# Byte copies of embedding columns from ready addresses on VectorE (DeepFM, one core)

**Profiler page.** The page is one execution under the profiler, slowest core; times in us unless marked ns, Lnnn a source line. Parts: engine busy times, 40 slices in busy tenths (PEclk is TensorE's granted clock), DMA queues, the critical chain, the costliest instruction groups (busy, mean ns, idle before and its releaser), DMA issues.

```text
span 5974.7 us, 139570 instructions
## 1 busy us (share of the span) xinstructions
PE 4259.8 (71%) x16396; PEld 2604.6 (44%) x16396; DVE 3835.7 (64%) x22820; ACT 1.9 (0%) x3; POOL 4400.0 (74%) x4664
## 2 busy tenths in 40 slices
PE   4776777767777777676777767776777777777777
PEld 3443444444444444444444444444444444444444
DVE  3665676666666666666666666766666666666666
ACT  0000000000000000000000000000000000000000
POOL 7777777777777777777777777777777777777773
PEclk7888898888888888888888888988889888888888
DMA  5222222222222222222222222222222222222220
GB/s 158 30 33 32 31 33 33 33 32 32 33 32 32 32 32 33 33 32 31 32 34 32 32 31 33 33 33 32 31 34 33 32 32 32 32 32 33 32 32 16
DMA packets 228322, 209.47 MB, mean 35 GB/s; under 512 B 130228, under 2 KB 152084, under 8 KB 226772
## 3 DMA queue, kind: packets, MB, share of 16 engines
q0 software_dynamic: 149120, 155.38, 16.9%
q1 hardware_dynamic: 49088, 29.58, 5.5%
q10 hardware_dynamic: 28948, 13.74, 4.2%
HBM read 197.90 MB, written 0.39 MB: 33 GB/s over the span
## 4 chain that ended last, share of the span: by engine, by line
SPq 40%; ACTq 18%; issue 17%; DMA 11%; DVE 8%; PE 4%; DVEq 3%; ACT 0%
SPq L265 30%; ACTq L265 15%; DMA rows<-hw_table 10%; SPq L260 8%; ACTq L260 4%; DVE col_rows L513 3%; DVEq L510 2%; PE h_ps L382 2%; DVE xT L500 1%; DVE q_ps L543 1%; PE y_ps L399 1%; PE x_ps L366 1%; DVE y_ps L580 1%; DVE y_ps L582 1%; PE q_ps L384 0%
## 5 line engine op out<-in xcount | busy, mean ns | idle before, releaser
L328 POOL DMA_INDIRECT rows<-table,index x4660 | 4399.8, 944 | 1499.8 <-issue 1382.6
L382 PE MATMUL h_ps<-w_sb,xT 128*128 128x465 f32 x5120 | 2699.0, 611 | 991.6 <-DVE xT L500 989.9
L513 DVE COPY col_rows<-col_sb 128x1 f32 x16384 | 1931.5, 154 | 1002.1 <-issue 994.1
L384 PEld LDWEIGHTS q_ps<-wt_sb,xT 128*128 128x128 f32 x5120 | 1049.1, 205 | 1159.4 <-issue 1159.4
L382 PEld LDWEIGHTS h_ps<-w_sb,xT 128*128 128x128 f32 x5120 | 856.6, 208 | 1123.0 <-issue 651.7
L384 PE MATMUL q_ps<-wt_sb,xT 128*128 128x128 f32 x5120 | 1040.8, 287 | 0.0
L500 DVE TENSOR_TENSOR xT<-x_ps,gate_sb 128x512 f32<-128x512 f32 (+1 forms) x640 | 425.6, 665 | 855.8 <-PE x_ps L366 639.1
L399 PE MATMUL y_ps<-w_sb,hT 100*128 100x400 f32 x2048 | 841.6, 560 | 18.5 <-DVE hT L597 17.2
L366 PE MATMUL x_ps<-const_sb,rows 128*128 128x128 f32 x2432 | 391.1, 283 | 642.9 <-DMA rows<-hw_table 642.9
L366 PEld LDWEIGHTS x_ps<-const_sb,rows 128*128 128x128 f32 x2432 | 293.5, 146 | 655.1 <-DMA rows<-hw_table 592.7
L399 PEld LDWEIGHTS y_ps<-w_sb,hT 100*128 100x128 f32 x2048 | 418.9, 215 | 307.4 <-issue 92.9
(11 more groups left out here) (78 smaller groups left out, 805.0 us busy)
## 6 DMA issues: line engine op xcount, KB each, us to landing
rows<-hw_table ACTq DMA_DIRECT2D x13056, 0.3 KB
rows<-hw_table SPq DMA_DIRECT2D x13056, 0.3 KB
rows<-table,index POOLq DMA_INDIRECT x4660, 3.4
keys<-col_keys SPq DMA_DIRECT2D x128, 128.0 KB
col_sb<-col_table ACTq DMA_DIRECT2D x1, 6500.0 KB, 35.6
w_sb<-w SPq DMA_DIRECT2D x5, 928.0 KB, 40.0
rx_sb<-rx SPq DMA_DIRECT2D x1, 2457.0 KB, 43.5
col_stage<-col_index SPq DMA_DIRECT2D x128, 0.5 KB
```

Source lines behind the costliest of these rows:

```text
L328: pool.indirect_dma_start(rows[:, slot, f // 2, f % 2 * EW:(f % 2 + 1) * EW], None, table, bass.IndirectOffsetOnAxis(ap=index[:, slot, f:f ...
L382: nc.tensor.matmul(h_ps[slot][:, 0:H2], xT[:, buf, j, :], w1_sb[:, k, :], start=(k == 0), stop=(k == PAIRS - 1))
L384: last = nc.tensor.matmul(q_ps[buf][:, j, :], xT[:, buf, j, :], wt_sb[:, k, :], start=True, stop=True)
L513: last = nc.vector.tensor_copy(col_rows[:, s:s + 1], col_sb[:, bass.ds(at, 1)])
```

**Old kernel.**

- median of 3 runs (lowest to highest): 5979.52 us (5978.73 to 5982.88)
- the profiled execution: 5976.53 us, span 5974.7 us
- PE busy: 4259.8 us (71%)
- DVE busy: 3835.7 us (64%), 22,820 instructions
- GpSimd (POOL) busy: 4400.0 us (74%), and idle 1382.6 us of issue before its gathers
- mean granted TensorE clock: 0.868 of full speed
- L513, the column copies: 16,384, 1931.5 us busy, 154 ns each; idle 1002.1 us before them, 994.1 of it issue

**Reference program.**

```python
idx = x + OFFSETS[None, :]
sv = sigmoid(sparse_var * 15.0); sv = where(sv > 0.001, sv, 0.0)
embed_x = emb_table[idx] * sv
trans = einsum('bfi,foi->bfo', embed_x, Wt) + bt
sum_f = trans.sum(axis=1)
fm = 0.5 * sum(sum_f * sum_f - (trans * trans).sum(axis=1), axis=-1, keepdims=True)
lin = lin_table[idx].sum(axis=1) + lin_bias
h = embed_x.reshape(B, -1)
for W, b, g, be in ((W1, b1, g1, be1), (W2, b2, g2, be2), (W3, b3, g3, be3)):
    h = relu((h @ W + b) * (BN_INV * g) + be)
return sigmoid(squeeze(lin + fm + h @ Wout + bout, axis=1))
```

**Patch.** The indices are turned into byte addresses in SBUF once, in the setup, by one more DVE instruction (index x 4 + 16,512) for all tiles. The column table is the first tensor placed in SBUF by the kernel, so that its address is the constant 16,512. The copies then read and write four bytes instead of one 32-bit word, and the register that was loaded is used as the address as it stands; before, each copy was preceded by register arithmetic that made the address from the index. Two semaphore counts move by one for the added instruction.

```diff
--- before.py
+++ after.py
@@ -41,6 +41,8 @@
 REGS = 32
 ROW_BYTES = 4 * EW
 
+WORD = 4
+COL_BASE = 16512
 COL_GROUP = 16
 COL_GROUPS = P // COL_GROUP
 COL_AHEAD = 2
@@ -101,6 +103,7 @@
             return ctx.enter_context(nc.semaphore(name))
 
 
+        col_sb = sb("col_sb", [P, COLS])
         rx_sb = sb("rx_sb", [P, (TILES + 2) * F], I32)
         index = sb("index", [P, 2, F], I32)
         rows = sb("rows", [P, 2, PAIRS - 1, 2 * EW])
@@ -109,7 +112,6 @@
         hw_offset = sb("hw_offset", [P, HW_WORDS], I32)
         stages = sb("stages", [2 * STAGES, STAGE_ROWS], I32)
         stage = [[stages[STAGES * q + s:STAGES * q + s + 1, :] for s in range(STAGES)] for q in range(2)]
-        col_sb = sb("col_sb", [P, COLS])
         col_lin_sb = sb("col_lin_sb", [P, LO_PASSES, HIS])
         hi_iota_sb = sb("hi_iota_sb", [P, HIS])
         col_raw = sb("col_raw", [TILES, P], I32)
@@ -163,6 +165,7 @@
                       h_ps[1].ap().rearrange("p (j n) -> p j n", j=CP),
                       y_ps.ap().rearrange("p (j n) -> p j n", j=CP))
 
+        col_bytes = col_sb[:, :].bitcast(U8)
         identity = const_sb[:, C_ID:C_ID + P]
         coefs = const_sb[:, C_COEF:C_COEF + PARTS]
         hw_bytes = {f: one.rearrange("v e -> (v e)").bitcast(U8)
@@ -509,8 +512,8 @@
                 regs = [dve.alloc_register(f"{name}_{s}") for s in ss]
                 dve.load(regs, col_stage[slot][0:1, ss[0]:ss[-1] + 1])
                 for s, reg in zip(ss, regs):
-                    at = dve.snap(reg, donate=True, min_val=0, max_val=COLS - 1)
-                    last = nc.vector.tensor_copy(col_rows[:, s:s + 1], col_sb[:, bass.ds(at, 1)])
+                    first = dve.snap(reg, donate=True, min_val=COL_BASE, max_val=COL_BASE + (COLS - 1) * WORD)
+                    last = nc.vector.tensor_copy(col_rows[:, s:s + 1].bitcast(U8), col_bytes[:, bass.ds(first - COL_BASE, WORD)])
                 last.then_inc(col_copied, 1)
 
             def match_keys(t, nth, slot):
@@ -693,7 +696,10 @@
             nc.vector.tensor_copy(col_key[:, 0, :], col_first[:, :]).then_inc(col_keys_ready, 1)
             dve.wait_ge(col_keys_ready, 2)
             nc.vector.scalar_tensor_tensor(col_first[:, :], col_key[:, 1, :], -float(COLS), col_raw[:, :], ALU.mult,
-                                           ALU.add).then_inc(col_keys_ready, 2)
+                                           ALU.add).then_inc(col_step, 1)
+            dve.wait_ge(col_step, 2)
+            nc.vector.tensor_scalar(col_first[:, :], col_first[:, :], float(WORD), float(COL_BASE), ALU.mult,
+                                    ALU.add).then_inc(col_keys_ready, 2)
             dve.sem_inc(col_freed, 2)
             nc.vector.memset(rx_sb[:, TILES * F:(TILES + 2) * F], 0)
             nc.vector.memset(scale_sb[:, 0, H:H1], 1.0)
@@ -749,9 +755,9 @@
 
             nc.vector.tensor_scalar(hi_raw[:, :], rx_sb[:, COL_FIELD:TILES * F:F], LO.bit_length() - 1, None,
                                     ALU.arith_shift_right).then_inc(col_step, 1)
-            dve.wait_ge(col_step, 2)
+            dve.wait_ge(col_step, 3)
             nc.vector.tensor_copy(hi_all[:, :], hi_raw[:, :]).then_inc(col_step, 1)
-            dve.wait_ge(col_step, 3)
+            dve.wait_ge(col_step, 4)
             for c in range(CHUNKS):
                 if c == CHUNKS - 1:
                     dve.wait_ge(col_in, 32)
```

**After the run.** Faster: a run takes 0.92% less time than it did.

| | median us (lowest to highest) | ratio to the kernel before, 95% interval |
|---|---|---|
| before | 5980.64 (5978.73 to 5982.88) | |
| after | 5924.38 (5923.46 to 5926.51) | 0.9908 (0.9893 to 0.9923) |

The change saves 56 us. The two profiled executions are 50 us apart, as that of the kernel before (5976.53 us) lies 4 us under its median here and that of the changed kernel (5926.51 us) 2 us over its own. The profiled execution of the changed kernel has a span of 5924.7 us and 123,187 instructions, 16,383 fewer than before: one for each of the 16,384 copies is gone, and the setup has one more.

The account below looks back on a forecast made before the run. The prediction took SyncE's and ScalarE's row fetches and GpSimd's gathers to pace the tiles. It subtracted 78 us for the copies on the chain of waits from 5979.5 us, giving about 5903 us, range 5855 to 5970 us.

Parts of the forecast that it names:

- forecast of a small gain: Whole kernel: 5979.5 us falls to about 5903 us; faster by over 0.2% given a chance of 0.80.
- The size of a copy's saving: DVE's column copies: removing the register operation between two copies saves about 50 of 114 ns each, 0.82 ms over 16,384.
- Little of it sets the end: Of DVE's 0.82 ms little shortens the kernel, as SyncE's and ScalarE's row fetches and GpSimd's gathers pace the tiles.
- ceiling: GpSimd's waits for DVE's indices, 105 us over the whole span, are the most a quicker DVE can give.
- The term of the sum: Copies on the chain of waits: 3% of the span, 179 us, at 50 of 114 ns gives a 78 us gain.
- The forecast's other side: DVE's copies: register-addressed copy itself sets 114 ns, four-byte form adds 10 ns, kernel takes 5995 us; slower, chance 0.06.

**Why the forecast of a small gain held, and what of its sum was off.**

**The main cause.** Each of the 16,384 column copies had a register instruction of 46 ns of DVE's sequencer ahead of it, and without it copies start 71 ns apart instead of 115. With the four-byte copy kept and one register operation put back, the kernel took 5971 us, ratio 0.9994 (0.9984 to 1.0003) to the kernel before: the register operation makes the effect, and no part of the byte form in it can be shown. Of the 872 us that DVE is spared, 50 reach the end of the profiled execution: 35 because GpSimd stalls less for DVE's indices, and 18 because less work is left behind the last gather, less 3 in the gathers themselves.

**The size of a copy's saving: near.** The prediction took 50 ns for each copy, from 114 ns down to some 65, by the distance at which DVE starts other short instructions. Measured were 44 ns of start to start by the medians (115 to 71). The Trainium skill, "VectorE: DVE Perf Modes", section on the TRN2 errata, gives an SBUF-to-SBUF instruction of VectorE 58 cycles and its elements divided by the multiplier of its perf mode; for four elements without a multiplier, at the 0.96 GHz that the same section gives, that is an estimate of 65 ns. The 71 ns measured here are close, and a little above it. The prediction did not count the halts in the midst of a group of 16 copies (neighbouring starts 250 to 600 ns apart), 382 before and 1 after. With them the mean distance fell from 123 to 73 ns, so that the forecast 50 ns came out by luck: some 9 of them are the halts. The idle time in front of copies fell by 267 us and their busy time by 605 us, so that DVE's total, forecast as 0.82 ms, came to 0.87 ms.

**Little of it sets the end: right.** The prediction said that the row fetches and the gathers pace the tiles and that GpSimd's wait for DVE, 105 us by its estimate (113.4 by the whole trace), is a ceiling. With a quarter of the row fetches left out, the kernel took 5858.8 us with the change and 5859.3 us without it: with timely rows, 0.9 ms of DVE's time is worth nothing. As a ceiling the wait was not the right quantity: its 135 waits hold GpSimd's ordinary gap of 0.30 us each, some 41 us that no quicker DVE removes, and 18 us of the gain came from behind the last gather, where GpSimd no longer waits; the time with the gathers nearly unbroken, 5858 us, lies 116 us below the kernel before (5975 us in the same session).

**The term of the sum: mis-sized.** The prediction took the copies' share of the chain of waits, 3% of the span or 179 us, times 50 / 114, as the gain: 78 us. It came to 56 us. With the 44 ns measured the same term is 69 us; the rest is that the chain's share is not a price. In the chain after, DVE, its sequencer and the issue of all engines hold 20% of the span, where they held 28%, a drop of 8 points or about 490 us, and the time fell by 50 us, for TensorE's steps took over (4% to 9%) and the other parts grew with them. A return is the way through TensorE and DVE from a landed row to the next fetch. Moving TensorE's second hidden layer out of it made SyncE wait 32 us less and the kernel no faster (5924.9 us). The chain lists some 36 returns, and the copies in all of them count in the share; but after the first tiles GpSimd stalls behind one only about once in 16 tiles, and what the change took from the stalls at these eight places (52.9 us down to 17.7 us) is most of the gain.

**How much is left.** With every second copy left out the kernel took 5903.5 us, 21 us less than with all, for another half a millisecond of DVE's time: the stalls and the remainder shrink on, and the gathers give part of it back by taking 12 us longer. Two other paces are nearly equal: in 16 tiles GpSimd issues 582 gathers, one every 1.25 us, which is some 727 us, and each of the two fetch queues lands 1,664 rows, one every 0.437 us, which is 727 us too (both worked out from the changed kernel's trace). That DVE's part is small for that reason fits, but no run shows it.

**The rivals.** The forecast's other side, that the register operation hides beside the copy, is refuted by the 71 ns. A second one is that the old form slowed the gathers. No sign of it is seen here: a gather takes 944 ns beside the fp32 copies, 944 ns beside byte copies with a register operation, and 945 ns after the change, with 3.4 us from issue to landing before and after. The Trainium skill, "SBUF — State Buffer", section on SBUF's two separate sides, says that an fp32 copy within SBUF can lock GpSimd out of a shared port while it writes descriptors for its DMAs. Beside these copies of one element the figures above show no such lock.

**Left open.** What in the DMA path makes a row land only every 0.437 us, why gathers get slower beside fewer copies, and why DVE halts at places that are 128 of its instructions apart.

**What to carry to other kernels.**

Where many tiny instructions take their addresses from registers, prepare the addresses once in memory in the form in which the instruction uses them: the register instruction between two copies cost 44 of 115 ns here. What such a saving is worth is not read from the share of the engine in the chain of waits, but from the engine that works through: cut the span along it into work, stalls and the remainder behind its last instruction, and ask which stalls get shorter. Leaving out part of the feeding work (here a quarter of the fetches) on both sides of a change shows quickly whether the change pays by itself.

**What the hardware showed that was not expected.**

A DMA of one 260-byte row lands 0.9 us after its issue when about three are outstanding (a quarter of the fetches left out, median) and 12.5 us after it when 29 are (the changed kernel, median), and up to about 40 were outstanding in a queue. Both queues then land one row every 0.437 us on average, while SyncE issues one every 0.32 us after a load of 32 registers of some 2.1 us, which makes 0.39 us a row by estimate; the latency in the chain of waits, about 17 us a return, is a line of rows and not the time of a transfer.

A copy of four bytes shows a mean duration of 196 ns where that of one fp32 word shows 154 ns, and yet copies follow each other faster: for instructions that overlap, the distance between starts counts and not the duration.
